# Masking both diagonal blocks of a head's first two query tiles with one product of 256 columns

## The chip, the cores and the metric

The kernel runs on one core of one Trainium2 chip. The metric is the device time of the launch in microseconds; where several runs were made, their median.

## The reference

Four blocks follow one another on x of shape (4, 512, 512), each as x + block(layernorm(x)): a causal grouped-query attention with rotary embedding (32 query heads and 8 key heads of 16 dimensions), a feed-forward with 4-bit weights and low-rank terms, a causal attention with biases and 32 key heads, and the same feed-forward again. What matters for the change is the causal softmax of both attentions:

```python
scores = jnp.einsum('bhqd,bhkd->bhqk', q, k_h) / math.sqrt(HEAD_DIM)
causal = jnp.triu(jnp.ones((t, t), dtype=bool), k=1)
scores = jnp.where(causal[None, None], jnp.finfo(scores.dtype).min, scores)
attn = jax.nn.softmax(scores, axis=-1)
ctx = jnp.einsum('bhqk,bhkd->bhqd', attn, v_h)
```

## The kernel before

Both attentions are built by one function, `attention`, with names `aa` and `ab`. There are 4 sequences (b) of 512 tokens in 4 tiles of P = 128, and the 32 heads are taken two at a time: 16 pairs (s) a sequence. Queries and keys stand in `stacks` as stacked bf16 parts, 96 rows for the products of this change.

The softmax needs each query's maximum score before the exponentials. So the scores are computed twice. The first time, `max_scores` puts queries on the partitions and keys in the columns of a bank of `maxima` (three PSUM banks of 512 float columns), `reduce_max` on VectorE takes the maximum of each row, `split_max` on GpSimd splits it in three bf16 parts, and TensorE turns these into rows (L1199). The second time, `exp_scores` (L1215) computes the scores with the keys on the partitions and with the maximum subtracted through three further rows. ScalarE takes the exponential from PSUM (L921), GpSimd clears what lies above the diagonal there (L774), and `values` (L1236) multiplies with v.

The change lies in `max_scores(b, s, k)`, which runs for k = 0 to 5 in each pair. k % 2 is the head of the pair. For k = 0 and 1 the bank takes the head's first two query tiles: tile 0 has 128 keys in columns 0 to 127, tile 1 has 256 keys in columns 128 to 383. For k = 2 and 3 it takes query tile 2 with 384 keys, for k = 4 and 5 tile 3 with 512. Every tile is made by `block_scores`: a product of the scores (L1175), and on top of it a product that adds the mask to the 128 columns of the diagonal block (L1176). That one has the bf16 identity `identb` as its weights and streams `mask_qk`, 128 x 128 with -1e30 above the diagonal and zero elsewhere. Each product brings a weight load of its own.

Before its first product a bank's call waits until VectorE has freed the bank (`maxima_freed`), and its last product signals `maxima_filled`. On VectorE `reduce_max` waits for that signal. For k < 2 it then reduces columns 0 to 127 (L1031) and columns 128 to 383 (L1032); for the others it makes one reduction (L1035).

The order on TensorE is written out by hand in `part`. A pair has 5 steps: each begins with `exp_scores` for this pair and is followed by `max_scores` for the pair two ahead, for k = 0, 1, 2, 3 and then 4 and 5 (`MAXIMA_AT`). Behind these come the transposed maxima, the values of two earlier pairs, and the projections and transposes that a plan puts at fixed steps.

Of the kernel before, what the change touches and what calls it, by code (L numbers as in the profile page):

```python
# [24 lines left out]
P = 128  # L25
# [13 lines left out]
STK = PARTS * HD  # L39
# [370 lines left out]
def attention(nc, phase, stale, name, consts, xt, region, kept, w_sems, begin_next, x_dram, y_dram, w_dram, kv_heads,  # L410
# [4 lines left out]
    identf, identb, mask_qk = consts  # L415
# [26 lines left out]
    with ExitStack() as ctx:  # L442
# [3 lines left out]
        maxima = ctx.enter_context(nc.psum_tensor(f"{name}_maxima", [P, MAXIMA, EW], F32))  # L446
# [120 lines left out]
        def unit(s):  # L567
            return s // STEPS
# [5 lines left out]
        def heads(s, i):  # L574

            h = 2 * (s % STEPS) + i
            return h, HU + h // rep, h // rep
# [562 lines left out]
        def _(pe):  # L1140
# [32 lines left out]
            def block_scores(out, lhs, rhs, mask, diag):  # L1173

                pe.matmul(out, lhs, rhs, start=True, stop=False, skip_group_check=True)  # L1175
                return pe.matmul(out[:, diag:diag + P], identb[:], mask[:], start=False, stop=True,  # L1176
                                 skip_group_check=True)
# [6 lines left out]
            def max_scores(b, s, k):  # L1184

                mb, nth = k % MAXIMA, MB * s + k // MAXIMA
                pe.wait_ge(maxima_freed[mb].sem, maxima_freed[mb].at(b, nth))
                st, (h, hk, _) = stacks[:, unit(s) % 2], heads(s, k % 2)
                for qt in ((0, 1) if k < 2 else (1 + k // 2,)):
                    n, at = (qt + 1) * P, P if qt == 1 else 0  # L1190
                    mm = block_scores(maxima[:, mb, at:at + n], st[0:STK, h, qt * P:(qt + 1) * P],
                                      st[0:STK, hk, 0:n], mask_qk, qt * P)
                mm.then_inc(maxima_filled[mb].sem, 1)

            def max_transposes(b, s):
# [63 lines left out]
            def part(region, where, b0):  # L1259
                for pos, step in enumerate(region[0]):  # L1260
                    if step is not None:
                        bs, s, i = step
                        b = b0 + bs
                        exp_scores(b, s, i)
                        if i == TRANSPOSE_AT and (after := following(region, b, s, 1)) is not None:
                            max_transposes(*after)
                        ahead, ks = MAXIMA_AT[i]
                        if (after := following(region, b, s, ahead)) is not None:
                            for k in ks:
                                if not rope and k == 0 and after[1] % STEPS == 0:  # L1270
                                    stacked(after[0], unit(after[1]))
                                if rope and k % 2 == 0 and after[1] % STEPS == 0:

                                    banks.all_emptied(pe, where, [("T", unit(after[1]), t, p)
                                                                  for t in ((0, 1), (2,), (3,))[k // 2]
                                                                  for p in range(TPARTS)])
                                max_scores(*after, k)
                        if i == VALUES_AT and s % 2 == 0 and (before := preceding(region, b, s, 1)) is not None:
                            values(where, before[0], before[1] // 2, following(region, b, s, 1) is not None)
# [50 lines left out]
                    if step is None:  # L1330
                        if region is table.head and region[0][pos + 1] is not None:
                            pe.wait_ge(ones_set, 2)
                            pe.wait_ge(av_cleared, 1)
                            if rope:
                                banks.all_emptied(pe, where, [("T", 0, t, p)
                                                              for t in range(NT) for p in range(TPARTS)])
                            else:
                                stacked(0, 0)
                            for k in range(6):
                                max_scores(0, 0, k)  # L1340
                            max_transposes(0, 0)
                            for k in range(FIRST):
                                max_scores(0, 1, k)
                        if region is table.tail and region[0][pos - 1] is not None:
                            values(where, b0, QUADS - 1, False)
# [595 lines left out]
```

## Time and profile before

| | |
|---|---|
| time, median of 3 runs | 1864.1 us (1847.99 to 1868.69) |
| the profiled execution's own time | 1864.23 us |
| its span, first to last instruction | 1862.1 us |
| mean granted TensorE clock | 0.955 |
| busy share: TensorE, its weight loads, VectorE, ScalarE, GpSimd | 89%, 62%, 59%, 46%, 32% |
| first attention (with its scores), about | 42 to 549 us |
| second attention (with its scores), about | 939 to 1498 us |

A row of the trace gives an instruction's start and length. Products of TensorE are pipelined: the length of one includes its way through the array, so products that follow each other overlap, and the distance between their starts says what one costs. PEld rows are weight loads. PEclk is the granted TensorE clock as a share of 2.4 GHz. A name such as `aa_maxima<-mask_qk,identb 128*128 128x128` is output and inputs, size of the weights, and partitions by columns of the streamed operand.

### The profile page before, as it was taken

Reading aid. Unit: us, or ns where it says so; the run is one execution under the profiler, and the core shown is the slowest. Engines: PE = TensorE matmul, PEld = TensorE weight load, DVE = VectorE, ACT = ScalarE, POOL = GpSimd, SP = SyncE. Lnnn points to the kernel's source line nnn. Section 1 sums busy time; section 2 is a strip of 40 time slices with the busy share of each in tenths; the row PEclk is TensorE's granted clock in tenths of the full one; section 3 lists DMA queues with packets and bytes.
Section 4 is the critical chain, followed back from the end, with each engine's and each line's share of the span. In section 5 each row is a group of like instructions: output and inputs, shape, how many; then the busy total and the mean of one; then the engine's idle time right before and its main releaser. Section 6 shows DMA issues by size and latency. Waiting matters only on the chain. (4 is left out here: it accounts for less than half of the span.)

```text
span 1862.1 us, 31544 instructions
## 1 busy us (share of the span) xinstructions
PE 1663.4 (89%) x10736; PEld 1159.2 (62%) x10736; DVE 1098.9 (59%) x2401; ACT 862.2 (46%) x1537; POOL 594.1 (32%) x1542
## 2 busy tenths in 40 slices
PE   5888989989987999999678899889899878999997
PEld 4555655655645777877555566566466456777785
DVE  6777677676663845545455655655654638464543
ACT  4556555555552545435334443443444435454441
POOL 3445344444340312213124333333433312131211
PEclk9999999999997999999889899999899899999999
DMA  2000100100114410112333533433453335201010
GB/s 103 2 25 14 36 24 13 36 25 14 36 36 137 152 68 1 68 38 70 110 51 47 80 59 69 75 54 69 69 70 64 52 112 179 79 23 68 0 45 23
DMA packets 78117, 106.95 MB, mean 57 GB/s; under 512 B 13194, under 2 KB 49674, under 8 KB 77972
## 3 DMA queue, kind: packets, MB, share of 16 engines
q1 hardware_dynamic: 77972, 105.10, 23.4%
q8 instruction: 81, 1.33, 0.3%
q14 instruction: 64, 0.52, 0.1%
HBM read 62.34 MB, written 16.78 MB: 42 GB/s over the span
## 5 line engine op out<-in xcount | busy, mean ns | idle before, releaser
L1495 POOL TENSOR_TENSOR f_ht<-f_work,f_ht 128x512 fp32r<-128x512 f32 (+1 forms) x88 | 114.5, 1305 | 513.6 <-ACT f_ht L1553 513.6
L921 ACT ACTIVATE aa_region<-aa_scores 128x512 f32<-128x512 f32 x320 | 184.7, 599 | 84.0 <-PE aa_scores L1215 80.9
L921 ACT ACTIVATE ab_region<-ab_scores 128x512 f32<-128x512 f32 x320 | 181.2, 601 | 73.4 <-PE ab_scores L1215 72.8
L1638 DVE TENSOR_TENSOR f_work<-f_ring,f_work 128x512 f32<-128x512 f32 (+1 forms) x176 | 120.4, 689 | 133.9 <-ACT f_work L1542 111.8
L1542 ACT ACTIVATE f_work<-f_ring,f_scales 128x512 f32<-128x512 f32 (+1 forms) x176 | 120.3, 685 | 165.8 <-PE f_ring L295 165.4
L295 PE MATMUL f_ring<-xt,f_up_codes 128*128 128x512 f32 (+1 forms) x704 | 180.1, 398 | 8.9 <-DVE f_work L1638 4.5
L295 PE MATMUL f_ring<-f_dcodes,f_ht 128*128 128x512 f32 (+1 forms) x704 | 174.5, 402 | 9.9 <-DVE f_down_x L1607 9.4
L295 PE MATMUL f_ring<-xt,f_gate_codes 128*128 128x512 f32 (+1 forms) x704 | 181.7, 401 | 0.0
L774 POOL TENSOR_SCALAR_AFFINE_SELECT ab_region<-ab_region 128x256 f32<-128x256 f32 (+1 forms) x320 | 115.1, 366 | 182.7 <-ACT ab_region L921 182.1
L1175 PE MATMUL ab_maxima<-ab_stacks 96*128 96x128 bf16 (+3 forms) x512 | 143.7, 318 | 25.1 <-DMA ab_stacks<-ab_parted 13.6
L1175 PE MATMUL aa_maxima<-aa_stacks 96*128 96x128 bf16 (+3 forms) x512 | 142.9, 313 | 25.5 <-DVE aa_nmax L1035 17.7
L295 PEld LDWEIGHTS f_ring<-f_dcodes,f_ht 128*128 128x128 f32 (+1 forms) x704 | 131.9, 190 | 47.1 <-DVE f_down_x L1607 12.9
L1035 DVE TENSOR_REDUCE ab_nmax<-ab_maxima 128x1 f32<-128x384 f32 (+1 forms) x256 | 148.2, 617 | 18.9 <-PE ab_maxima L1176 16.7
L295 PEld LDWEIGHTS f_ring<-xt,f_up_codes 128*128 128x128 f32 (+1 forms) x704 | 130.9, 187 | 45.2 <-DVE f_work L1638 7.9
L295 PEld LDWEIGHTS f_ring<-xt,f_gate_codes 128*128 128x128 f32 (+1 forms) x704 | 132.9, 189 | 33.8
L1035 DVE TENSOR_REDUCE aa_nmax<-aa_maxima 128x1 f32<-128x384 f32 (+1 forms) x256 | 146.8, 615 | 3.6 <-PE aa_maxima L1176 2.5
L1215 PE MATMUL ab_scores<-ab_stacks 99*128 99x512 bf16 (+3 forms) x512 | 127.1, 311 | 24.2 <-DMA ab_stacks<-ab_rowparts 20.4
L774 POOL TENSOR_SCALAR_AFFINE_SELECT aa_region<-aa_region 128x256 f32<-128x256 f32 (+1 forms) x320 | 112.6, 365 | 106.5 <-ACT aa_region L921 105.6
L1215 PE MATMUL aa_scores<-aa_stacks 99*128 99x512 bf16 (+3 forms) x512 | 125.9, 308 | 7.3 <-DMA aa_stacks<-aa_rowparts 3.7
L1176 PE MATMUL ab_maxima<-mask_qk,identb 128*128 128x128 bf16 x512 | 110.1, 227 | 0.0
L1176 PE MATMUL aa_maxima<-mask_qk,identb 128*128 128x128 bf16 x512 | 109.5, 226 | 0.0
L295 PE MATMUL ab_tasks<-xt,ab_w 128*128 128x512 f32 x384 | 97.6, 403 | 6.8 <-DVE ab_w L963 6.8
(190 smaller groups left out, 3067.2 us busy)
## 6 DMA issues: line engine op xcount, KB each, us to landing
ab_stacks<-ab_parted SPq DMA_DIRECT2D x192, 128.0 KB, 4.2
f_raw<-mid SPq DMA_DIRECT2D x32, 256.0 KB, 4.5
f_x<-mid SPq DMA_DIRECT2D x28, 256.0 KB, 4.2
f_raw<-in_gate_q SPq DMA_DIRECT2D x10, 512.0 KB, 5.4
f_raw<-in_up_q SPq DMA_DIRECT2D x10, 512.0 KB, 4.2
f_raw<-in_down_q SPq DMA_DIRECT2D x10, 512.0 KB, 3.9
aa_x<-in_x SPq DMA_DIRECT2D x18, 256.0 KB, 2.9
ab_x<-mid SPq DMA_DIRECT2D x18, 256.0 KB, 3.1
```

What stands on the lines that cost most here:

```text
L295: mm = pe.matmul(out, w, x, start=start and i == 0, stop=stop and i == len(pairs) - 1)
L774: pool.affine_select(out=blocks, in_=blocks, compare_op=ALU.is_ge, fill=0.0, base=0, pattern=[[0, 1 if i < 2 else 2], [1, P]], channel_mul ...
L921: act.activation(probs[:, s // 2 % 2, SUB * (s % 2) + i, :], scores[:, sbk, :], ACT.Exp, scale=0.25).then_inc(scores_freed[sbk].sem, 1)
L1035: last = dve.tensor_reduce(nm[:, h, qt:qt + 1], src[:, 0:(qt + 1) * P], AX_X, ALU.max, negate=True)
L1175: pe.matmul(out, lhs, rhs, start=True, stop=False, skip_group_check=True)
L1176: return pe.matmul(out[:, diag:diag + P], identb[:], mask[:], start=False, stop=True, skip_group_check=True)
L1215: mm = pe.matmul(scores[:, sbk, at:at + n], st[:, hk, kb * P:(kb + 1) * P], st[:, h, kb * P:T], start=True, stop=True)
L1495: pool.tensor_tensor(ht[0:r, LO, n, :], hid[0:r, n % 2, :], ht[0:r, HI, n, :].bitcast(F32), ALU.subtract).then_inc(hid_lo.sem, 1)
L1542: act.activation(scaled[0:r, j, :], src, ACT.Identity, scale=scales[0:r, j, n:n + 1])\
L1638: dve.tensor_tensor(dst, src, scaled[0:r, j, :], ALU.add)\
```

## The change

For k = 0 and 1 the loop over the two query tiles no longer calls `block_scores`. Both score products are issued first, of which only the first has `start`, and then one product adds the mask to both diagonal blocks. They are columns 0 to 127 and 256 to 383 of the bank, the first and third of its four blocks of 128. The operand that it streams is `mask_qk` read twice, through a step of zero, so 256 columns. That product signals `maxima_filled`. For k = 2 to 5 the calls are as before. A pair has six mask products in place of eight.

```diff
--- before.py
+++ after.py
@@ -1186,10 +1186,17 @@
                 mb, nth = k % MAXIMA, MB * s + k // MAXIMA
                 pe.wait_ge(maxima_freed[mb].sem, maxima_freed[mb].at(b, nth))
                 st, (h, hk, _) = stacks[:, unit(s) % 2], heads(s, k % 2)
-                for qt in ((0, 1) if k < 2 else (1 + k // 2,)):
-                    n, at = (qt + 1) * P, P if qt == 1 else 0
-                    mm = block_scores(maxima[:, mb, at:at + n], st[0:STK, h, qt * P:(qt + 1) * P],
-                                      st[0:STK, hk, 0:n], mask_qk, qt * P)
+                if k < 2:
+                    for qt in (0, 1):
+                        pe.matmul(maxima[:, mb, qt * P:(2 * qt + 1) * P], st[0:STK, h, qt * P:(qt + 1) * P],
+                                  st[0:STK, hk, 0:(qt + 1) * P], start=qt == 0, stop=False, skip_group_check=True)
+                    diagonals = maxima[:, mb, :].rearrange("p (a n) -> p a n", n=P)[:, 0:3:2, :]
+                    mm = pe.matmul(diagonals, identb[:], mask_qk[:].unsqueeze(1).broadcast_to([P, 2, P]),
+                                   start=False, stop=True, skip_group_check=True)
+                else:
+                    qt = 1 + k // 2
+                    mm = block_scores(maxima[:, mb, 0:(qt + 1) * P], st[0:STK, h, qt * P:(qt + 1) * P],
+                                      st[0:STK, hk, 0:(qt + 1) * P], mask_qk, qt * P)
                 mm.then_inc(maxima_filled[mb].sem, 1)
 
             def max_transposes(b, s):
```

## Rows read from the trace of the kernel before

**Rows 1.** The page's busy time and share of the span of each engine.
```profile
PE 1663.4 (89%) x10736; PEld 1159.2 (62%) x10736; DVE 1098.9 (59%) x2401; ACT 862.2 (46%) x1537; POOL 594.1 (32%) x1542
```

**Rows 2.** The view of stretches, busy time of each engine in each; of both attentions, then of two parts.
```profile
core 0: us, PE busy (x) PEld busy (x) DVE busy (x) ACT busy (x) POOL busy (x), PEclk, DMA share, GB/s
42.00:549.00 507.00, 451.43 (x3824) 290.12 (x3825) 364.19 (x937) 272.87 (x511) 225.81 (x745) 0.95 0.07 21
939.00:1498.00 559.00, 504.79 (x3779) 327.01 (x3779) 317.65 (x770) 244.37 (x463) 199.11 (x607) 0.95 0.38 62
200.00:300.00 100.00, 90.30 (x790) 60.27 (x791) 74.41 (x192) 57.10 (x106) 46.07 (x150) 0.97 0.09 26
300.00:400.00 100.00, 88.67 (x689) 56.75 (x687) 66.95 (x175) 47.41 (x92) 40.20 (x133) 0.93 0.09 28
```

**Rows 3.** TensorE's waits: engine, line, waited for, us, times, longest; by attention.
```profile
PE aa_maxima L1175 <- DVE aa_nmax L1035: 17.7, 23, 1.4
...
PE ab_scores L1215 <- DMA ab_stacks<-ab_rowparts: 20.4, 15, 2.4
...
PE ab_maxima L1175 <- DVE ab_nmax L1035: 8.7, 17, 1.6
```

**Rows 4.** TensorE's products by line and shape.
```profile
L1176 PE MATMUL ab_maxima<-mask_qk,identb 128*128 128x128 bf16 x512 | 110.1, 227 | 0.0
L1176 PE MATMUL aa_maxima<-mask_qk,identb 128*128 128x128 bf16 x512 | 109.5, 226 | 0.0
...
L1175 PE MATMUL aa_maxima<-aa_stacks 96*128 96x256 bf16 x128 | 36.1, 282 | 0.0
...
L1175 PE MATMUL aa_maxima<-aa_stacks 96*128 96x128 bf16 x128 | 28.7, 225 | 1.6 <-ACT aa_stacks L582 1.6
```

**Rows 5.** Timeline at full clock: start us, us, engine, line, operation.
```profile
42.70 0.22 PE L1175 MATMUL aa_maxima<-aa_stacks 96*128 96x128 bf16 x1 [1.56 <-ACT aa_stacks L582]
42.70 0.10 PEld L1176 LDWEIGHTS aa_maxima<-mask_qk,identb 128*128 128x128 bf16 x1
42.75 0.22 PE L1176 MATMUL aa_maxima<-mask_qk,identb 128*128 128x128 bf16 x1
42.75 0.10 PEld L1175 LDWEIGHTS aa_maxima<-aa_stacks 96*128 96x128 bf16 x1
42.81 0.27 PE L1175 MATMUL aa_maxima<-aa_stacks 96*128 96x256 bf16 x1
...
42.92 0.22 PE L1176 MATMUL aa_maxima<-mask_qk,identb 128*128 128x128 bf16 x1
...
43.27 0.33 PE L1175 MATMUL aa_maxima<-aa_stacks 96*128 96x384 bf16 x1
```

**Rows 6.** Timeline at the lower clock, TensorE alone.
```profile
48.62 0.31 PE L1175 MATMUL aa_maxima<-aa_stacks 96*128 96x128 bf16 x1
48.72 0.31 PE L1176 MATMUL aa_maxima<-mask_qk,identb 128*128 128x128 bf16 x1
...
49.15 0.53 PE L1175 MATMUL aa_maxima<-aa_stacks 96*128 96x384 bf16 x1
```

**Rows 7.** Weight loads of the mask line, by shape.
```profile
L1176 PEld LDWEIGHTS aa_maxima<-mask_qk,identb 128*128 128x128 bf16 x512 | 51.6, 101 | 14.3 <-issue 1.6
```

**Rows 8.** Timeline at full clock: four float transposes and what follows them.
```profile
314.00 0.61 PE L1244 MATMUL aa_tasks<-identf,aa_avs 128*128 128x128 f32 x4
314.45 0.33 PE L1215 MATMUL aa_scores<-aa_stacks 99*128 99x384 bf16 x1
```

**Rows 9.** VectorE's waits for a mask product, by attention.
```profile
DVE aa_nmax L1031 <- PE aa_maxima L1176: 25.6, 21, 3.4
...
DVE ab_nmax L1031 <- PE ab_maxima L1176: 77.8, 43, 3.8
```

**Rows 10.** Products with a repeated operand and with a plain one.
```profile
L295 PE MATMUL ab_tasks<-ab_sel,ab_bias_qk 128*128 128x512 f32 x32 | 12.5, 389 | 0.0
...
L295 PE MATMUL ab_tasks<-ab_bias,ab_sel 128*128 128x512 f32 x16 | 6.2, 390 | 0.0
```

## The prediction

> **What bounds the kernel now.** I read the share of each engine first. TensorE is busy for 1663.4 of 1862.1 us, 89%; the next engine, VectorE, for 59% [rows 1]. The view of stretches then says where that holds. The grouped-query attention (stage 42 to 549 us) has TensorE busy for 451.43 of 507 us, and the second attention (939 to 1498 us) for 504.79 of 559 [rows 2]. So TensorE sets the pace in both attentions, where the change lies. The busy figure is not the same as a full pipe, because a product's length in the trace includes its way through the array: the row of the next product begins before the last one's ends. Hence I take the cost of a product from start to start, not from its length. The waits of TensorE's products finish the picture: where the engine stood still in the attentions, it waited for a reduction that frees a `maxima` bank (17.7 and 8.7 us) or for a DMA (20.4 us), to name the longest on L1175 and L1215 [rows 3]. None of these is a wait on a mask product. The chain that ended last goes back no further than the second feed-forward, so it says nothing here.
>
> **How often the changed code runs.** The mask line L1176 has 512 products of 128 columns in each attention, and L1175 has 128 products of 128 columns and 128 of 256 in the first [rows 4]; the second runs the same loop, with as many pairs. A score product of 128 columns is the first query tile of one head, so there are 128 heads' groups in each attention, 256 in all. Each group is now four products: scores of 128 columns, mask 128, scores of 256, mask 128. Afterwards it is three: scores of 128, scores of 256, mask of 256. Removed are 256 products and 256 weight loads of `identb`. The streamed columns stay 640 a group. Nothing is added on VectorE, ScalarE, GpSimd or a queue, and no wait is added or moved: the group still waits once for its bank ahead of its first product and signals once with its last.
>
> **What a merged pair of mask products costs.** At full clock, two groups in a row start at 42.70 us, and what follows them starts at 43.27 us [rows 5]. That is 570 ns for 8 products with 1280 columns. At 2.4 GHz the columns alone are 1280 / 2.4 = 533 ns, so a product has (570 - 533) / 8 = 4.6 ns besides its columns; the trace rounds to 10 ns, so between 3 and 6. The single steps agree: 128-column products start 0.05 to 0.06 us apart, and what follows a 256-column product starts 0.11 us after it. At the lower clock, 1.2 GHz, one group takes 48.62 to 49.15 us [rows 6], 530 ns, and its 640 columns are 533 ns: nothing is left over, and the change saves nothing there. The mean granted clock is 0.95 in both attentions [rows 2], so about a tenth of the time is at the lower level. The sum:
> - 256 products less, 4.6 ns each: 1.18 us.
> - times 0.9 for the share at full clock: 1.06 us. The part before one of TensorE's own waits is handed back: it is idle or unaccounted in 55.6 of 507 us and 54.2 of 559 us [rows 2], again about a tenth. That leaves 1.06 x 0.9, rounded 1.0 us.
>
> **The weight loads** lie beside the products. L1176's load takes 101 ns in the mean [rows 7], longer than the step of a 128-column product, 128 / 2.4 + 4.6 = 58 ns. Yet at full clock the loads at 42.70 and 42.75 us start 0.05 us apart, each with the product before its own [rows 5]: they overlap each other and the products, and taking one away uncovers nothing. I cost 256 loads at nothing. If that cover were gone, one load would show 101 - 58 = 43 ns, 256 of them 11.0 us.
>
> **The order within the group.** The second score product now follows the first directly instead of a mask product. Both steps are the step after a 128-column product, 0.06 us [rows 5]. VectorE is released by the group's last product. Now that product starts 0.22 to 0.23 us after the group and takes 0.22 us [rows 5], so it ends at 0.45; afterwards it starts at 0.17 and takes, by the rows of 256 columns, 0.28 us [rows 4]: 0.45 again. The reductions of L1031, which waited 25.6 and 77.8 us for a mask product [rows 9], are released at the same moment within 5 ns.
>
> **What the trace doesn't show** is a product like the new one: its moving operand is one block read twice, and its output is two blocks of a bank with a gap between them. For the operand the nearest rows are the bias products of the second attention. `ab_sel,ab_bias_qk` streams one block four times and takes 389 ns, `ab_bias,ab_sel` streams 512 plain columns and takes 390 [rows 10]: a repeated block costs nothing. For the gap no product is a witness. The lower bound is nothing; it may also be that skipping a block saves nothing below that, since the columns must stream. The upper bound is the slowest stream of 128 columns into a whole-height output that the trace has: the float transposes of L1244, of which four take from 314.00 to 314.45 us [rows 8], 112 ns each, twice a bf16 product's. At that rate the new product would take 2 x 112 = 224 ns and not 111, which is 113 ns more. I take nothing, because the address of an output isn't what those transposes differ in (their data is float, twice as wide), and because the outputs of L1175 and L1176 start anywhere in a bank at one step time.
>
> **The sum.** The profiled execution took 1864.2 us, span 1862.1 and 2.1 around it; the median of the three runs is 1864.1, so the two are the same number for this. 1864.2 - 1.0 = 1863.2 us, a change of 0.05%. The three runs of before are 1847.99, 1864.1 and 1868.69, so 20.7 us apart: a measurement of this kernel can't tell less than about 1% (18.6 us) from no change, and this is eighteen times less.
>
> **Rivals.**
>
> 1. *The weight loads are a part of the pace after all, 1853 us.* For it: a load lasts 101 ns and TensorE's load path is busy for 290 of 507 us [rows 2], and each 128-column product brings one; wherever the queue has run dry, as behind a wait, load and product stand one after the other, and the merged product saves one load's exposed part. Price: 43 ns x 256 = 11.0 us, plus the 1.0: 1864.2 - 12.0 = 1852.2, at its full size. Against it: the start-to-start times, 0.06 us with a load in each [rows 5]. The Trainium skill (TensorE: Matmul & The Clock Gate, section "Back-to-back issue gap") gives this rival its rule: in a stream of load and product pairs both set the spacing, about 81 ns for each product at 128 columns and 131 at 512. On a line between these, 98 ns at 256 columns, an estimate from that page, the merge saves 2 x 81 - 98 = 64 ns, 256 times 16.4 us, and the kernel would take 1847.8. By that rule a group of four takes 341 ns, and the trace has 285 [rows 5]; the trace disagrees.
>
> 2. *The new product streams slowly, 1892 us, slower than before.* One mechanism: PSUM writes with a gap, or the operand's restart, halve the rate of the new product. Price: 113 ns x 256 = 28.9 us at full size, 1864.2 - 1.0 + 28.9 = 1892.1. It decides from 73 ns a product (18.6 us / 256). For it: no row shows such an output. Against it: the repeated operand is free [rows 10], and both operands are small bf16 blocks.
>
> 3. *The change doesn't do what it says, 1864 us.* If the output of two blocks were issued as two products of 128 columns, the rows would have eight masks a pair again, and only the order would differ. Nothing in the profile speaks for it but that no two-block output is there.
>
> 4. *The granted clock falls otherwise.* It is 0.97 in 200 to 300 us and 0.93 in 300 to 400 us with the same work [rows 2], and where it is low the step of a 128-column product is 0.10 us [rows 6] and not 0.06. A hundredth of the mean clock, 0.955, is worth up to 1862 x 0.01 / 0.955 = 19.5 us. The change moves starts by a few ns, which can shift single stretches either way but has no direction: 1844 to 1883 for a hundredth either way.
>
> **From this to the numbers.** The forecast, no change to be seen at 1863.2 us, has 0.78. The exposed loads have 0.09, 0.02 of that as far as over 1% faster (if the loads cost more than the row bounds). The slow product has 0.05, the product split again 0.03, the clock shifted by a hundredth 0.05 (0.03 faster, 0.02 slower). So faster by over 1%: 0.03 + 0.02 = 0.05. Slower by over 1%: 0.05 + 0.02 = 0.07. Within 1%: 0.88. The range runs from the fastest run of before less the saving (1848.0 - 1.0 = 1847.0), which takes in the exposed loads at 1852.2, to just above the slowest (1868.7), 1870. Outside are the slow product, the shifted clock and the tail of the loads, 0.12.
>
> **What would show it.** In the profile after, L1176's groups should have 384 products in each attention, 128 of them of 256 columns, and the weight loads of that line should be 384 as well. A new group at full clock should start its three products 0.06 and 0.11 us apart and the next product 0.11 us after the last, 0.28 us in all where it was 0.29. At the lower clock it should stay 0.53. The line of the new product should have a mean of some 0.28 us. A step of 0.22 us behind the new product would be rival 2; steps as forecast and yet attentions that are together some 11 us shorter would be rival 1; 512 mask products would be rival 3. The forecast is wrong if the time moves by more than 1% while the steps are as said: then the waits of TensorE or the clock have moved.

## The result, and the profile after

| | before | after |
|---|---|---|
| median | 1861.98 us (20 runs, 1847.99 to 1870.11) | 1854.05 us (20 runs, 1845.21 to 1864.1) |
| ratio | | 0.9959, 95% interval 0.9946 to 0.9972 |
| the profiled execution | 1864.23 us, clock 0.955 | 1857.82 us, clock 0.955 |

The change is worth 0.41%, 7.6 us by the ratio (the two medians are 7.9 apart). That is within 1% of no change, where the forecast put 0.88 of the chance, but well clear of zero and not the 1.0 us of the forecast's sum. The two profiled executions show the same mean clock, 0.955, yet each kernel's runs spread over some 20 us, so one profile against one can't say where 7.6 us went. What it can say is what a group costs.

The page's line of busy time after:

```profile
PE 1655.8 (89%) x10480; PEld 1148.5 (62%) x10480; DVE 1098.4 (59%) x2401; ACT 862.7 (46%) x1537; POOL 593.9 (32%) x1542
```

TensorE has 256 products and 256 loads fewer than in [rows 1], and is busy for 7.6 us less; the other engines are as before. That this is the figure of the gain is chance: with the 256 products back but in the new order (e2_order below), the profiled execution has 1657.7 us; a product's row is also longer at the lower clock, 0.42 us against 0.27 for the new one in the timelines below. The products by line and shape, as [rows 4]; L1191 is now the line of the scores for k = 0 and 1, L1194 that of the new product:

```profile
L1176 PE MATMUL ab_maxima<-mask_qk,identb 128*128 128x128 bf16 x256 | 59.3, 232 | 0.0
L1176 PE MATMUL aa_maxima<-mask_qk,identb 128*128 128x128 bf16 x256 | 57.8, 226 | 0.0
...
L1194 PE MATMUL ab_maxima<-mask_qk,identb 128*128 128x256 bf16 x128 | 35.8, 280 | 0.0
L1194 PE MATMUL aa_maxima<-mask_qk,identb 128*128 128x256 bf16 x128 | 35.8, 280 | 0.0
...
L1191 PE MATMUL aa_maxima<-aa_stacks 96*128 96x256 bf16 x128 | 35.5, 277 | 0.0
...
L1191 PE MATMUL aa_maxima<-aa_stacks 96*128 96x128 bf16 x128 | 28.7, 224 | 1.2 <-ACT aa_stacks L582 1.2
```

The mask line L1176 has 256 products in each attention and the new line 128 of 256 columns, 384 in all where there were 512. The new product takes 280 ns, as the score product of 256 columns does (277), so neither the operand that is read twice nor the gap in the output shows in its length. The loads of both lines in the first attention, as [rows 7]:

```profile
L1176 PEld LDWEIGHTS aa_maxima<-mask_qk,identb 128*128 128x128 bf16 x256 | 25.8, 101 | 0.8
...
L1194 PEld LDWEIGHTS aa_maxima<-mask_qk,identb 128*128 128x128 bf16 x128 | 12.6, 98 | 0.0
```

The steps, in the timeline of TensorE at full clock and, after the dots, at the lower one, as [rows 5, 6]; a row marked x2 holds the two score products of a group:

```profile
41.78 0.33 PE L1191 MATMUL aa_maxima<-aa_stacks 96*128 96x128 bf16 x2 [1.18 <-ACT aa_stacks L582]
41.95 0.27 PE L1194 MATMUL aa_maxima<-mask_qk,identb 128*128 128x256 bf16 x1
42.06 0.33 PE L1191 MATMUL aa_maxima<-aa_stacks 96*128 96x128 bf16 x2
42.23 0.27 PE L1194 MATMUL aa_maxima<-mask_qk,identb 128*128 128x256 bf16 x1
42.34 0.33 PE L1175 MATMUL aa_maxima<-aa_stacks 96*128 96x384 bf16 x1
...
47.70 0.53 PE L1191 MATMUL aa_maxima<-aa_stacks 96*128 96x128 bf16 x2
48.02 0.42 PE L1194 MATMUL aa_maxima<-mask_qk,identb 128*128 128x256 bf16 x1
48.23 0.53 PE L1175 MATMUL aa_maxima<-aa_stacks 96*128 96x384 bf16 x1
```

Two groups take 41.78 to 42.34 us, 560 ns where they took 570. The new product starts 0.17 us after its group and what follows comes 0.11 us later. Two groups are a small sample at rows of 10 ns. Over all groups at full clock, some 240 in each trace, the median distance from a group's first product to what follows it is 288 ns before (59, 58, 112 and 58 from start to start) and 280 ns after (59, 108 and 112). So the merge saves 8 ns a group at full clock, 2.0 us for 256, where the prediction had 4.6 ns and 1.2 us. At the lower clock a group takes 47.70 to 48.23, 530 ns as before. The stretches of the two attentions, as [rows 2]:

```profile
core 0: us, PE busy (x) PEld busy (x) DVE busy (x) ACT busy (x) POOL busy (x), PEclk, DMA share, GB/s
42.00:549.00 507.00, 449.65 (x3743) 286.26 (x3742) 365.32 (x939) 276.77 (x518) 228.58 (x755) 0.96 0.07 23
...
939.00:1498.00 559.00, 502.35 (x3666) 320.87 (x3665) 312.41 (x754) 248.01 (x471) 200.69 (x611) 0.95 0.38 64
```

Two of TensorE's waits, as [rows 3], and its wait for the parts of the maxima (13.5 us before), are about as large as before (all of TensorE's waits together are 187.8 us before and 188.7 after), and so are VectorE's waits for the last product of a group, as [rows 9]:

```profile
PE ab_scores L1222 <- DMA ab_stacks<-ab_rowparts: 22.1, 16, 2.5
PE aa_maxima L1175 <- DVE aa_nmax L1035: 18.1, 24, 1.4
...
PE aa_av L1206 <- POOL aa_nparts L763: 14.4, 18, 2.6
```

```profile
DVE ab_nmax L1031 <- PE ab_maxima L1194: 80.4, 45, 3.6
...
DVE aa_nmax L1031 <- PE aa_maxima L1194: 25.1, 20, 3.8
```

So the steps are near those of the prediction, and what they save is 2.0 us at most. They don't show 7.6 us.

### The profile page after: what moved, and what is told of

Same layout as the page of the kernel before. It is cut to its first block and busy times, and to the rows that moved or that the text cites. A ratio compares the mean times of both kernels' runs of the same rounds, so it can differ in the third digit from the quotient of the medians.

```text
span 1855.7 us, 31032 instructions
## 1 busy us (share of the span) xinstructions
PE 1655.8 (89%) x10480; PEld 1148.5 (62%) x10480; DVE 1098.4 (59%) x2401; ACT 862.7 (46%) x1537; POOL 593.9 (32%) x1542
## 5 line engine op out<-in xcount | busy, mean ns | idle before, releaser
L1222 PE MATMUL ab_scores<-ab_stacks 99*128 99x512 bf16 (+3 forms) x512 | 127.5, 312 | 26.2 <-DMA ab_stacks<-ab_rowparts 22.1
L1175 PE MATMUL aa_maxima<-aa_stacks 96*128 96x384 bf16 (+1 forms) x256 | 91.2, 371 | 23.8 <-DVE aa_nmax L1035 18.1
L1175 PE MATMUL ab_maxima<-ab_stacks 96*128 96x384 bf16 (+1 forms) x256 | 92.8, 384 | 6.8 <-DVE ab_nmax L1035 3.6
L295 PEld LDWEIGHTS ab_tasks<-xt,ab_w 128*128 128x128 f32 x384 | 72.5, 195 | 22.5 <-issue 7.2
L1222 PEld LDWEIGHTS ab_scores<-ab_stacks 99*128 99x128 bf16 x512 | 43.3, 101 | 67.6 <-issue 44.1
```

The costliest lines, as they stand in the source:

```text
L295: mm = pe.matmul(out, w, x, start=start and i == 0, stop=stop and i == len(pairs) - 1)
L1222: mm = pe.matmul(scores[:, sbk, at:at + n], st[:, hk, kb * P:(kb + 1) * P], st[:, h, kb * P:T], start=True, stop=True)
```

## Experiments

Every run comes with the mean granted clock of TensorE. Two numbers separate the work from the clock: the mean clock itself, and time times clock, which is what the run would take if TensorE's clock had stood at its full level throughout and everything went with it. Not everything does: from run to run of one kernel the time falls by 1.5 us for each 0.001 of the clock, where the product assumes 1.95, so it takes somewhat too much off for the clock. Differences between kernels of like clock don't suffer from this; those between kernels whose clocks lie 0.01 apart are uncertain by some 4 us. For the two kernels the second number varies far less from run to run (a standard deviation of 2 to 3 us, where that of the time is 4 to 5). The runs of before that came with a clock are 98, from the four groups of experiments. Each ratio is against the runs of before that were made together with that kernel, so it can differ a little from the ratio of the medians in the table; for the changed kernel it is that of its first 20 runs. "Group" is the work of `max_scores` for k = 0 or 1, 256 in all.

| kernel | masks in a group | runs | median us | ratio to before (95%) | mean clock | mean of time x clock |
|---|---|---|---|---|---|---|
| before | 2 of 128, between the scores | 98 | 1861.2 | 1 | 0.9546 +- 0.0003 | 1776.9 +- 0.3 |
| changed | 1 of 256 | 32 | 1854.0 | 0.9959 (0.9946 to 0.9972) | 0.9579 +- 0.0005 | 1776.2 +- 0.3 |
| e1_again (12 of these 32) | 1 of 256 | 12 | 1853.8 | 0.9960 (0.9934 to 0.9986) | 0.9575 | 1776.4 |
| e2_order | 2 of 128, at the end | 12 | 1860.3 | 0.9987 (0.9966 to 1.0008) | 0.9549 | 1776.7 |
| e3_merged5 | 5 of 256 | 6 | 1892.3 | 1.0145 (1.0109 to 1.0182) | 0.9695 | 1834.2 |
| e4_split5 | 10 of 128 | 6 | 1890.2 | 1.0153 (1.0117 to 1.0188) | 0.9727 | 1840.2 |
| e5_tiny1 | 1 of 2, 1 of 256 | 12 | 1859.1 | 0.9988 (0.9967 to 1.0009) | 0.9561 | 1777.9 |
| e6_tiny8 | 8 of 2, 1 of 256 | 6 | 1878.7 | 1.0098 (1.0065 to 1.0132) | 0.9533 | 1793.1 |
| e7_nomask | none | 12 | 1863.4 | 1.0011 (0.9991 to 1.0032) | 0.9486 | 1767.3 |
| e8_aa_only | first attention 1 of 256, second as before | 12 | 1858.1 | 0.9974 (0.9949 to 0.9999) | 0.9567 | 1777.3 |
| e9_merged2 | 2 of 256 | 12 | 1856.1 | 0.9977 (0.9955 to 0.9999) | 0.9631 | 1788.2 |
| e10_merged2k1 | k = 0: 1 of 256, k = 1: 2 | 12 | 1854.4 | 0.9963 (0.9941 to 0.9986) | 0.9609 | 1782.1 |
| e11_split64 | 1 of 256; k = 2 to 5: 2 of 64 | 12 | 1857.9 | 0.9983 (0.9960 to 1.0006) | 0.9567 | 1776.9 |
| e12_split2 | 4 of 128 | 12 | 1863.0 | 1.0015 (0.9996 to 1.0034) | 0.9616 | 1790.5 |

The error of a mean clock from 12 runs is 0.0005 to 0.001, from 6 runs 0.0014 to 0.0024; that of time times clock 0.4 to 1.0 us, in e6_tiny8 2.1 us.

**e1_again: the changed kernel once more.**

> The changed kernel once more, for its clock and its stretches beside those of the kernels sent with it. In the first comparison it took 0.9959 of the time before (0.9946 to 0.9972), 7.6 us less, where the start-to-start times had given 1.0 us. Theory A (a product costs 4.6 ns besides its columns, and what lies above 1 us is the mean clock of TensorE): 1 to 2 us less at the same mean granted clock, and a mean clock above that of the kernel before. Theory B (each of the 256 removed product and load pairs costs some 30 ns, 7.6 us / 256): 7 to 8 us less at the same mean clock, ratio 0.996 again.

Measured: the gain is there again, and with it a higher clock. Time times clock is 1776.2 after and 1776.9 before, 0.7 +- 0.4 us apart, and the mean clocks are 0.0033 +- 0.0006 apart. 1776.2 / 0.9546 - 1776.2 / 0.9579 = 6.4 us. The other way to split it uses how time falls with the clock among the runs of one kernel, 1.5 us for each 0.001, in both kernels: at a clock of 0.956 the fitted lines stand at 1859.3 and 1857.1 us, 2.2 us apart, and the clock has the other 4.9. By either, most of the 7.1 us between the means comes with the clock: the higher clock is measured and priced, what causes it is not shown by this run. Theory B, 7 to 8 us at an equal clock, falls.

**e2_order: the order alone.**

```diff
-                    diagonals = maxima[:, mb, :].rearrange("p (a n) -> p a n", n=P)[:, 0:3:2, :]
-                    mm = pe.matmul(diagonals, identb[:], mask_qk[:].unsqueeze(1).broadcast_to([P, 2, P]),
-                                   start=False, stop=True, skip_group_check=True)
+                    for qt in (0, 1):
+                        mm = pe.matmul(maxima[:, mb, 2 * qt * P:(2 * qt + 1) * P], identb[:], mask_qk[:],
+                                       start=False, stop=qt == 1, skip_group_check=True)
```

> The order of the changed kernel (both score products, then the masks) with the mask as two products of 128 columns again, so eight products a pair and no merge. Theory A: as the kernel before, ratio 0.999 to 1.001. Theory B (the removed product and its load are what was gained): as the kernel before too, 1.000. Theory C (the order is what gained: the second score product no longer stands behind a mask product): 0.996, as the changed kernel.

Measured: 0.9987, with 1 in its interval, and the clock (0.9549) and time times clock (1776.7) of before. So the gain comes with the merged product, not with the order. 0.996 lies just outside the interval, and the mean time is 6.3 +- 1.6 us above that of the changed kernel.

**e3_merged5 and e4_split5: the mask five times, merged and split.**

```diff
-                    mm = pe.matmul(diagonals, identb[:], ...
+                    for n in range(5):
+                        mm = pe.matmul(diagonals, identb[:], ...     # e3
+                    for n in range(5):
+                        for qt in (0, 1):
+                            mm = pe.matmul(maxima[:, mb, 2 * qt * P:(2 * qt + 1) * P], identb[:], ...     # e4
```

> The changed kernel with its mask product of 256 columns five times instead of once (the same mask added again, what is already masked stays masked), 1024 products of 256 columns more. By the start-to-start time of 111 ns each at full clock: 114 us more than the changed kernel, by all theories, near 1970 us. If other engines' waits hide part of it, less.

> As the kernel with five products of 256 columns, but each as two of 128, so the same columns in 1280 products and weight loads more. Theory A (4.6 ns a product): 5.9 us more than with five merged products. Theory B (30 ns a product and load pair): 38 us more. The page's line of the weight load that does not hide (43 ns): 55 us more.

Measured: 1280 products and loads more at equal columns cost 1840.2 - 1834.2 = 6.0 +- 1.3 us of time times clock, which is 4.7 +- 1.0 ns each, beside the 4.6 ns of the forecast. In time they cost nothing that can be seen, 1890.2 against 1892.3 us. The pipe itself has less. Eight of the ten products of a group in e4 take 0.44 us, 312.82 to 313.26, 55 ns each:

```profile
312.82 0.61 PE L1195 MATMUL aa_maxima<-mask_qk,identb 128*128 128x128 bf16 x8
313.26 0.38 PE L1223 MATMUL aa_scores<-aa_stacks 99*128 99x384 bf16 x2
```

The median group at full clock is 725 ns in e4 and 713 in e3: 12 ns for five products more, 2.4 ns each, 3.1 us for all. So the agreement of 4.7 with 4.6 is no confirmation: the two products count different things, and by time times clock the price is not known to better than a nanosecond. But a price of 30 or 43 ns a product and load would be 38 or 55 us here. Theory B and the exposed load are excluded where products stand in a row. A load that shows only now and then, behind a wait, is not excluded by them; but e2_order, with the 256 products and loads back, has only 0.5 +- 0.6 us more of time times clock than the changed kernel, which leaves little room for it.
 The surprise is the price of the 1024 products of 256 columns. The timeline of e3 has them at 0.11 us each, as expected (0.54 us for five, 312.86 to 313.40):

```profile
312.69 0.33 PE L1191 MATMUL aa_maxima<-aa_stacks 96*128 96x128 bf16 x2
312.86 0.71 PE L1195 MATMUL aa_maxima<-mask_qk,identb 128*128 128x256 bf16 x5
313.40 0.33 PE L1223 MATMUL aa_scores<-aa_stacks 99*128 99x384 bf16 x1
```

That is 114 us of TensorE's time by the 111 ns of the forecast (111 us by the 108 ns of these rows), and the kernel grew by 38 us. In time times clock the cost is 1834.2 - 1776.2 = 58 us, half of the 114; much of the other half went into what had been waits. By the profiles all of TensorE's waits together are 148.1 us in e3 and 188.7 after the change, 41 us less. Three of TensorE's waits in e3, beside 18.1, 22.1 and 14.4 us after the change:

```profile
PE aa_maxima L1175 <- DVE aa_nmax L1035: 14.7, 21, 1.4
...
PE ab_scores L1223 <- DMA ab_stacks<-ab_rowparts: 10.7, 12, 1.7
...
PE aa_av L1207 <- POOL aa_nparts L763: 6.6, 10, 2.6
```

The 20 us between 58 and 38 are the clock, 0.9695 instead of 0.9579. The stretches of both attentions in e3 (the clock is the third number from the end, 0.99 and 0.96, where it was 0.96 and 0.95):

```profile
42.00:549.00 507.00, 473.91 (x4129) 328.78 (x4129) 360.24 (x921) 270.05 (x502) 222.16 (x733) 0.99 0.07 21
...
939.00:1498.00 559.00, 517.31 (x3946) 355.20 (x3947) 307.81 (x728) 240.49 (x448) 188.79 (x569) 0.96 0.38 63
```

**e5_tiny1 and e6_tiny8: products and loads without columns.**

```diff
+                    for n in range(1):     # e5; range(8) in e6
+                        pe.matmul(maxima[:, mb, 0:2], identb[:], mask_qk[:, 0:2],
+                                  start=False, stop=False, skip_group_check=True)
                     mm = pe.matmul(diagonals, identb[:], mask_qk[:].unsqueeze(1).broadcast_to([P, 2, P]),
```

> The changed kernel with one product of 2 columns more in each of the 256 groups (the first two mask columns added once more), so it has as many products and weight loads as the kernel before but the columns of the changed one. Theory A (a product costs 4.6 ns besides its columns; the rest of the gain is a higher mean clock of TensorE, 0.958 against 0.954): 1.4 us more at full clock; and time times mean clock, which was 1776.0 to 1776.8 for all kernels of one mask pass, stays within 2 us of 1776. Theory B (the pair of a product and a weight load is what costs, 30 ns): as the kernel before, ratio 1.000.

> The same with eight products of 2 columns a group, 2048 more products and weight loads than the changed kernel. By 4.6 ns and 0.8 ns of columns each: 11 us of TensorE's time. If a load can't be shorter than its product's neighbours let it be (a load lasts 98 ns and two of them can't run together): up to 98 ns each, 200 us. If loads can follow each other at the 58 ns seen beside 128 columns: 119 us. Theory A leaves open which; theory B wants 30 ns each, 61 us.

Measured, in the timeline of e6: the eight small products of a group start 0.025 us apart (317.68 to 317.88 us), and their eight loads run within 0.36 us, though the line of the loads gives each 97 ns:

```profile
317.57 0.36 PEld L1195 LDWEIGHTS aa_maxima<-mask_qk,identb 128*128 128x128 bf16 x8
317.68 0.34 PE L1195 MATMUL aa_maxima<-mask_qk,identb 128*128 128x2 bf16 x8
...
317.88 0.27 PE L1197 MATMUL aa_maxima<-mask_qk,identb 128*128 128x256 bf16 x1
```

```profile
L1195 PEld LDWEIGHTS aa_maxima<-mask_qk,identb 128*128 128x128 bf16 x1024 | 45.0, 97 | 2.0
```

So loads overlap one another down to a step of 25 ns, less than half of the 58 ns at which the kernel asks for them, so the load is no part of the pace of the group. The Trainium skill (TensorE: Matmul & The Clock Gate, section "LDWEIGHTS (loading the stationary operand)") puts a load at P / 1.2, 107 ns for 128 columns; that is near the length in the trace, but not the rate at which loads can follow each other. 2048 such pairs cost 1793.1 - 1776.2 = 17 +- 2 us of time times clock, 8 ns each, a third of their 25. The forecast had 4.6 ns and 0.8 ns of columns for such a product; it was a fifth of the 25 ns of the rows. One of them a group (e5) gives 1777.9 and a clock of 0.9561, between the two kernels: 1.7 +- 0.8 us are the direct price, and the clock is 0.0018 +- 0.0011 below that of the changed kernel, which may be half of its gain. Its ratio, 0.9988 with 1 in the interval, is also what theory B wants, but e4 has excluded that.

**e7_nomask: no mask product at all for k = 0 and 1.**

```diff
-                    diagonals = maxima[:, mb, :].rearrange("p (a n) -> p a n", n=P)[:, 0:3:2, :]
-                    mm = pe.matmul(diagonals, identb[:], mask_qk[:].unsqueeze(1).broadcast_to([P, 2, P]),
-                                   start=False, stop=True, skip_group_check=True)
```

The second score product then signals in place of the mask product.

> The changed kernel without any mask product for k = 0 and 1 (the maxima of the first two query tiles then also take in keys above the diagonal), 256 products of 256 columns fewer: 28.5 us of TensorE's time at 111 ns each. Five instead of one gave 38 us for 114 us of products, a third. By that, 10 us less than the changed kernel, near 1845 us; if less work lowers the mean clock as more work raised it (0.958 to 0.970), part of it is given back and the mean clock is below 0.958. If TensorE sets the pace throughout: 28 us less, 1826 us.

Measured: 28.5 us of TensorE's time were taken out, and the kernel became slower than the changed one, 1863.4 against 1854.0 us, as slow as before. Time times clock fell by 8.9 us, but the clock fell from 0.9579 to 0.9486 (0.0093 +- 0.0011). 1767.3 / 0.9486 - 1767.3 / 0.9579 = 18 us; by 1.5 us for each 0.001 it is 14 us. TensorE's waits together are 203.8 us in the profile, 15 more than after the change: much of what was taken out came back as waiting. The stretches of its two attentions, with clocks of 0.95 and 0.93:

```profile
42.00:549.00 507.00, 441.69 (x3584) 274.56 (x3588) 364.76 (x938) 275.07 (x515) 229.02 (x754) 0.95 0.07 21
...
939.00:1498.00 559.00, 498.33 (x3506) 313.83 (x3507) 313.41 (x760) 244.09 (x462) 198.93 (x606) 0.93 0.37 62
```

This shows most plainly that here the clock can go against the work and be worth more.

**e8_aa_only: the change in the first attention alone.**

```diff
-                if k < 2:
+                if k < 2 and not rope:     # the two calls of block_scores, as before
+                    ...
+                elif k < 2:
```

> The change in the first attention alone; the second masks its tiles as before. Theory A with the clock: between the two kernels, ratio 0.998, and the mean clock between 0.954 and 0.958. If the gain sits in the first attention alone: 0.996, and if in the second alone: 1.000.

Measured: 0.9974 and a clock of 0.9567, between the two kernels in both. Its clock is 0.0020 +- 0.0008 above before and 0.0012 +- 0.0009 below the changed kernel, and the interval of the ratio takes in 0.9959 and ends at 0.9999. So the run fits a gain from both attentions, but it doesn't exclude that the first holds nearly all of it.

**e9_merged2 and e10_merged2k1: a little more work.** The loop of e3 with 2, and with 1 + k, in place of 5.

> The changed kernel with its mask product of 256 columns twice, 256 products more. So far, time times mean clock and mean clock: none 1767.3 and 0.949, one 1776.2 and 0.958, five 1834.2 and 0.970. Clock theory: the products are paid in time times clock (9 to 15 us more, 1785 to 1791) and given back in part by a clock above 0.958. If the clock climbs as from none to one (to 0.967) the kernel takes 1846 to 1852 us and is faster than the changed one; if it climbs as from one to five (0.961), 1857 to 1864 us. A theory without the clock: 9 to 28 us more than the changed kernel at its clock of 0.958, 1863 to 1882 us.

> The second mask product of the run before only for the second head of a pair (k = 1), 128 products more than the changed kernel. Half of each term of the run before: time times clock 1781 to 1784, clock 0.959 to 0.963, 1849 to 1860 us. A theory without the clock: 4 to 14 us more than the changed kernel.

Measured: 1788.2 at 0.9631 and 1782.1 at 0.9609. 128 needless products of 256 columns, 14 us of TensorE's time, leave the time where it was (1854.4 against 1854.0 us, the means 0.3 +- 1.5 apart), and 256 of them, 28.5 us, cost 2 us (2.4 +- 1.2). A theory without the clock wanted at least 4 and 9. Neither beats the changed kernel.

**e11_split64: the change turned round elsewhere, and doubled.**

```diff
-                return pe.matmul(out[:, diag:diag + P], identb[:], mask[:], start=False, stop=True,
-                                 skip_group_check=True)
+                for c in (0, P // 2):
+                    mm = pe.matmul(out[:, diag + c:diag + c + P // 2], identb[:], mask[:, c:c + P // 2],
+                                   start=False, stop=c > 0, skip_group_check=True)
+                return mm
```

> The changed kernel with the mask products of k = 2 to 5 as two of 64 columns each: 512 more products and weight loads at the same columns, the change turned round and doubled, at other places. The direct term: 512 x 4.6 ns = 2.4 us of time times clock, 1778 to 1779. If the mean clock follows the number of products at equal columns, as between the two kernels (256 products, 0.958 against 0.954), it falls to about 0.951 and the kernel takes some 1870 us, ratio 1.004. If the clock of the changed kernel is higher for another reason, it stays at 0.958 and the kernel takes 1856 us, ratio 0.997.

Measured: time times clock 1776.9 (+ 0.7 +- 1.0, where 2.4 was expected) and a clock of 0.9567 +- 0.001. It did not fall to 0.951. So the clock does not simply follow the number of products and loads at equal columns, or at least not for the products of k = 2 to 5.

**e12_split2: merged against split with two passes.** e4 with 2 in place of 5.

> Two mask passes, as in the run with two merged products (time times clock 1788.2, clock 0.963, 1856 us), but each as two products of 128 columns: 512 more products and weight loads than there, at the same columns. The direct term: 512 x 4.6 ns = 2.4 us, to 1790.6. If a merge lifts the mean clock in general, as 0.954 to 0.958 with one pass, the clock here is 0.956 to 0.960 and the kernel takes 1866 to 1872 us. If it doesn't (with five passes it was 0.970 merged and 0.973 split), the clock is 0.963 again and the kernel takes some 1859 us, ratio 0.998 to 1.000.

Measured against e9: 1790.5 - 1788.2 = 2.3 +- 1.2 us of time times clock, where 512 x 4.6 ns = 2.4 were expected. The clock is 0.9616 against 0.9631, 0.0015 +- 0.0008 lower, and the kernel 1863.0 against 1856.1 us. The direct term fits again, though 4.5 +- 2.3 ns a product is a weak test. A lift of the clock by the merge is there at one pass (0.0033), perhaps at two (0.0015), and not at five (0.0032 the other way, +- 0.0023).

## Why the prediction was right or wrong

- **The count and the steps** were right within the 10 ns of the rows: 384 mask products in each attention, steps of 0.17 for the two score products and 0.11 for the mask, 0.28 us a group for 0.29, nothing at the lower clock [rows 5, 6].
- **4.6 ns for a product besides its columns** was too small for the one that was taken out: over all groups at full clock it is 8 ns, 2.0 us in place of 1.18. In a row of equal mask products it is 2.4 ns (e4 against e3) and for products of 2 columns the step is 25 ns, so there is no single number. The 4.7 ns by time times clock (e4 against e3) and 4.5 (e12 against e9) are near 4.6 within errors of 1.0 and 2.3.
- **The weight loads at nothing** was right as far as the runs resolve it, and e6 shows why: loads can follow each other every 25 ns, and the group asks for one in 58.
- **The new product at the plain rate** was right: 280 ns, 0.11 us to the next start. Rival 2 didn't happen, nor did rival 3.
- **"That leaves 1.06 x 0.9"**, nine tenths of TensorE's time reaching the end, was wrong as a general share. From 89% busy I had concluded that TensorE sets the pace. (The longest single wait of L1175, 13.6 us for the DMA of `ab_parted`, was also missing among the waits that the prediction named.) Of 28.5 us taken out (e7) 8.9 arrived in time times clock, of 28.5 put in (e9) 12, of 114 (e3) 58. A third to a half passes through (a fifth to a half if 1.5 us are taken for each 0.001 of the clock); the rest is taken up or given back by waits such as those on reductions and DMAs in [rows 3]. That the sum's 1.0 us lies near the measured 0.7 +- 0.4 of time times clock is luck in part: the saving in the pipe was nearly twice what it took, and the share of it that reaches the end about half of the 0.81 (0.9 x 0.9) assumed. The two errors cancel.
- **"The change moves starts by a few ns, which can shift single stretches either way but has no direction"** is the step that failed. The clock was a rival of mine with a price (19.5 us for a hundredth) and a chance of 0.05, and no direction. It had one: + 0.0033, 4.9 to 6.4 us of the 7.1 between the means. This is the term that carried the result. That the time still lies in the forecast's range is owed to the width of the range, not to its reasoning.
- **The exposed loads (rival 1)** named 1852.2 us, nearer to the measured 1854.05 than my own number. That nearness is chance: the full price of 43 ns is excluded by e4 and e6. By the 81 and 131 ns of the Trainium skill (TensorE: Matmul & The Clock Gate, "Back-to-back issue gap") splitting 1280 products of 256 columns into twice as many of half the size had to cost 1280 x 64 ns = 82 us, an estimate from that page. The runs show 6 us of time times clock, and the start-to-start times 12 ns a group, 3 us in all, so here they disagree with it by an order of magnitude.

**What stays open** is why the merge lifts the clock. In the profiles, a fall of the clock comes after TensorE has stood still for a part of the time. Two stretches of the kernel before, in the columns of [rows 2]:

```profile
116.00:122.50 6.50, 4.50 (x35) 2.79 (x33) 5.29 (x17) 3.57 (x8) 1.38 (x4) 1.00 0.01 3
122.60:126.00 3.40, 2.83 (x9) 2.56 (x10) 3.24 (x8) 0.51 (x2) 3.21 (x10) 0.51 0.22 79
```

From 116 to 122.5 us TensorE was busy for 4.50 of 6.50 us at a clock of 1.00; then the clock was 0.51. Why TensorE should spend less time at the lower clock with one product of 256 columns than with two of 128 no run told apart. The two kernels' own profiles don't help, as both have 0.955. It is not the order (e2), it is not the number of products alone (e11), and it fades as mask passes are added (e12, e4). A shift of the waits that happens to suit the changed kernel stands untested as a rival: every variant moves all later starts. e5 and e8, whose clocks lie between those of the two kernels, fit a graded effect, but each lies within two errors of at least one of the two.

## What to carry to other kernels

Where TensorE's granted clock moves, record it with each run and compare time times clock beside the time: it resolved differences of 1 us between kernels of like clock where the times spread over 20, and told apart what the work cost from what the clock added. For the price of a single product, take the start-to-start times over many groups: here the product taken out was worth 8 ns, where the sum from two groups had 4.6. A share of 89% busy is no proof that an engine sets the pace; repeating a harmless instruction and seeing what part of its price arrives is, and here it was a third to a half. And work taken from TensorE can be lost again: look at the mean clock before believing that a shorter stream is a faster kernel.

## What was not expected of the hardware

- Leaving out 28.5 us of products made the kernel 9 us slower than with them, as the mean granted clock fell from 0.9579 to 0.9486. Adding 14 us of needless products cost nothing that could be measured (0.3 +- 1.5 us).
- Products of 2 columns, each with its own load of 128 x 128 weights, start 25 ns apart.
- A product with an output of two blocks of 128 columns, 128 columns apart in one PSUM bank, and an operand that is read twice, streams at the rate of a plain one: 0.11 us a step for 256 columns.
